# A graph layer's Strassen stage: four products share two PSUM banks, a copy is dropped, and five sums move forward

**Profile.** The page is one execution under the profiler, slowest core; times in us unless marked ns, Lnnn a source line. Parts: engine busy times, 40 slices in busy tenths (PEclk is TensorE's granted clock), DMA queues, the critical chain, the costliest instruction groups (busy, mean ns, idle before and its releaser), DMA issues.

```text
span 166.3 us, 2203 instructions
## 1 busy us (share of the span) xinstructions
PE 160.0 (96%) x729; PEld 133.5 (80%) x729; DVE 131.5 (79%) x260; ACT 94.7 (57%) x171; POOL 31.3 (19%) x57
## 2 busy tenths in 40 slices
PE   6899999999999999999999999999999799999992
PEld 5568888888888888888888999998888587888881
DVE  1597888988888898699960999999999999956302
ACT  3856888888888927994052436338644736442000
POOL 5252555447545560000000000000000000000000
PEclk9999999999999999999999999999999999999999
DMA  5999999999995000000000980004000030003303
GB/s 164 399 405 412 399 412 415 407 413 407 404 296 142 0 0 0 0 0 2 4 21 16 328 339 4 0 0 163 0 2 4 0 126 0 0 0 128 126 4 126
DMA packets 8313, 25.22 MB, mean 152 GB/s; under 512 B 899, under 2 KB 2179, under 8 KB 8301
## 3 DMA queue, kind: packets, MB, share of 16 engines
q1 hardware_dynamic: 7869, 24.38, 38.9%
q10 hardware_dynamic: 432, 0.69, 1.2%
HBM read 22.14 MB, written 2.77 MB: 150 GB/s over the span
## 4 chain that ended last, share of the span: by engine, by line
PE 79%; DVE 13%; DMA 3%; issue 2%; SPq 0%; ACT 0%; DVEq 0%
PE bank L911 48%; PE bank L956 28%; DVE ring L695 5%; DMA AT<-in_adj_t_dram 3%; DVE AT L751 2%; DVE x_res L765 2%; PE bank L1002 1%; DVE x_res L754 1%; PE bank L963 1%; DVE AT L745 1%; PE bank L965 1%; DVE t_odd L732 1%; DVE ring L652 1%; ACT ring L429 0%; DVE S L576 0%
## 5 line engine op out<-in xcount | busy, mean ns | idle before, releaser
L911 PE MATMUL bank<-g,ring 128*128 128x512 f32 (+1 forms) x352 | 80.2, 390 | 0.0
L911 PEld LDWEIGHTS bank<-g,ring 128*128 128x128 f32 (+1 forms) x352 | 66.0, 188 | 14.2 <-issue 0.4
L429 ACT CAST ring<-AT 128x512 fp32r<-128x512 f32 (+1 forms) x49 | 28.0, 587 | 29.1 <-PE bank L956 24.9
L956 PE MATMUL bank<-ring,z 128*128 128x330 f32 (+1 forms) x210 | 39.5, 347 | 0.0
L956 PEld LDWEIGHTS bank<-ring,z 128*128 128x128 f32 x210 | 35.3, 189 | 3.6
L695 DVE TENSOR_TENSOR ring<-AT,ring 128x512 fp32r<-128x512 f32 (+1 forms) x45 | 27.7, 641 | 2.3 <-ACT ring L429 2.2
L765 DVE TENSOR_TENSOR x_res<-x_res,bank 128x512 f32<-128x512 f32 (+1 forms) x16 | 9.6, 633 | 8.4 <-PE bank L956 8.4
L336 POOL TENSOR_TENSOR power<-base,neg_half 128x2 f32<-128x2 f32 (+1 forms) x11 | 13.9, 1260 | 9.7 <-DVE base L607 9.7
L956 PE MATMUL bank<-ring,t_odd 128*128 128x512 f32 x60 | 14.2, 393 | 0.9 <-DVE x_res L765 0.9
L956 PE MATMUL bank<-ring,t_even 128*128 128x512 f32 x60 | 14.3, 392 | 0.0
L956 PEld LDWEIGHTS bank<-ring,t_odd 128*128 128x128 f32 x60 | 11.2, 188 | 3.7 <-issue 1.3
(11 more groups left out here) (82 smaller groups left out, 139.2 us busy)
## 6 DMA issues: line engine op xcount, KB each, us to landing
S<-in_adj_dram SPq DMA_DIRECT2D x9, 677.0 KB, 8.1
AT<-in_adj_t_dram SPq DMA_DIRECT2D x9, 677.0 KB, 9.3
x_in<-in_x_dram SPq DMA_DIRECT2D x11, 256.0 KB, 6.6
x_res<-in_x_t_dram SPq DMA_DIRECT2D x1, 2708.0 KB, 9.2
out_t_dram<-x_res SPq DMA_DIRECT2D x8, 256.0 KB, 2.1
out_t_dram<-x_res SPq DMA_DIRECT2D x4, 165.0 KB, 2.1
S<-in_adj_dram SPq DMA_DIRECT2D x1, 512.0 KB, 6.2
AT<-in_adj_t_dram SPq DMA_DIRECT2D x1, 512.0 KB, 6.9
```

What stands on the lines that cost most here:

```text
L429: nc.scalar.copy(piece(q)[:, 0, 0:cols.stop - cols.start], AT[:, k, cols]).then_inc(heads, 1)
L911: return nc.tensor.matmul(dst, stationary, rhs[0:r, parts[1], :], start=first, stop=final)
L956: last = nc.tensor.matmul(dst[:, cols], stationary(parts[0]), moving[:, parts[1], cols], start=first and parts == (0, 0), stop=final and p ...
```

**Starting point.**

- Time, median of 3 runs: 167.82 us (167.79 to 168.29)
- The profiled execution: 167.99 us, span 166.3 us
- TensorE (PE) busy: 160.0 us, 96% of the span
- VectorE (DVE) busy: 131.5 us, 79%
- ScalarE (ACT) busy: 94.7 us, 57%
- GpSimd (POOL) busy: 31.3 us, 19%
- Chain that ended last, by engine: PE 79%, DVE 13%, DMA 3%, issue 2%

**Reference program.**

```python
def _L0_gnn_ref(x, Coefficient2, A):
    adj = adjacent_mat((A_c + A_c.T) * 0.5)   # adds eye, scales rows and columns by deg ** -0.5
    y = Coefficient2 @ adj                    # Coefficient2 is adj again, as the layer is called
    return y @ x
x = x + _L0_gnn_ref(relu(layernorm(x)), adj, adj)
```

**Modification.** The first part: product six gathers on top of product one in banks 0 and 1, product seven on top of these, and product four on top of all three. VectorE adds the two banks to `x_res` after P1, P6, P7 and P4, so the sums that need product one have it. Product two, which gathered on top of product one, opens banks 2 and 3 by itself, and the tail of its quarter goes there. Before, ScalarE copied product one to SBUF (`p1_copy`) and VectorE added the copy to three quarters of the result (`add_p1`, two banks wide each time); the copy, its buffer and these adds go. P6 now waits for the adds of P1's banks (`p1_added`), where P2 waited for the copies.

The second part: `make_s1`, five sums of `AT` blocks, is issued after the second of stage two's three columns, where it was issued after the third.

The third part: `subtract_tails` is issued after P5's pieces, where it was issued between P7's. The address of `t_even` and `t_odd` is rounded up to 128 bytes instead of 64.

```diff
-        t_at = g_at + -(-DB * N * 4 // 64) * 64
+        t_at = -(-(g_at + DB * N * 4) // 128) * 128
-        p1_copy = sb("p1_copy", [P, 2, PIECE], f32)
 ...
# ScalarE
-            def copy_p1(j):
-                act.wait_ge(p1_done, j + 1)
-                nc.scalar.copy(p1_copy[:, j, :], bank[j][:, :]).then_inc(p1_copied, 1)
 ...
-            head_p6(0)
-            head_p6(1)
-            copy_p1(0)
-            head_p6(2)
-            copy_p1(1)
-            head_p6(3)
-            head_p6(4)
+            for k in range(HB):
+                head_p6(k)
 ...
# VectorE
-            def add_p1(j0, cols):
-                nc.vector.tensor_tensor(x_res[:, j0:j0 + 2, cols], x_res[:, j0:j0 + 2, cols], p1_copy[:, :, :],
-                                        ALU.add).then_inc(p1_added, 1)
 ...
-            for k in range(HB):
-                make_s1(k)
+                if i == NB - 1:
+                    for k in range(HB):
+                        make_s1(k)
 ...
             for k in range(HB):
                 rest_piece(P6 + k, k, M1)
                 make_s3(k)
-            dve.wait_ge(p1_copied, 2)
-            add_p1(2, M1)
+                if 0 < k < 3:
+                    dve.wait_ge(p1_done, k)
+                    add_bank(bank[k - 1][:, :], k - 1, M1, p1_added)
             rest_tail_piece(TAIL_11, M1)
-            rest_piece(P7, 0, M1)
-            rest_piece(P7 + 1, 1, M1)
-            add_p1(2, M2)
-            subtract_tails()
-            for k in range(2, HB):
+            for k in range(HB):
                 rest_piece(P7 + k, k, M1)
             rest_tail_piece(TAIL_2, M2)
             for j in range(2):
                 dve.wait_ge(p6_done, j + 1)
-                dve.wait_ge(p1_added, 1)
-                add_bank(bank[2 + j][:, :], 2 + j, M1, p6_added)
+                add_bank(bank[j][:, :], 2 + j, M1, p6_added)
 ...
                 dve.wait_ge(c11_done, j + 1)
-                add_bank(bank[j][:, :], j, M1, result)
+                dve.wait_ge(p1_added, j + 1)
+                add_bank(bank[2 + j][:, :], j, M1, result)
 ...
             rest_t(t_even, t24[:, 1], 3)
-            add_p1(0, M2)
 ...
-                dve.wait_ge(p1_added, 2)
-                add_bank(bank[2 + j][:, :], 2 + j, M2, p7_added)
+                add_bank(bank[j][:, :], 2 + j, M2, p7_added)
 ...
+            subtract_tails()
             rest_tail_piece(TAIL_12, M1)
 ...
-                dve.wait_ge(p1_added, 3)
-                add_bank(bank[2 + j][:, :], j, M2, result)
+                add_bank(bank[j][:, :], j, M2, result)
# TensorE
             strassen(0, P1, of_z(0, 0), True, p1_done)
-            strassen(0, P2, of_z(1, 0), False, None, free=(p1_copied, 0))
+            strassen(2, P2, of_z(1, 0), True, None)
-            strassen(2, P6, of_t(t_even), True, p6_done)
+            strassen(0, P6, of_t(t_even), False, p6_done, free=(p1_added, 0))
 ...
-                with_tail(bank[j][:, :], TAIL_11, PIECE, j, False, True, True).then_inc(c11_done, 1)
+                with_tail(bank[2 + j][:, :], TAIL_11, PIECE, j, False, True).then_inc(c11_done, 1)
-            strassen(2, P7, of_t(t_odd), False, p7_done, free=(p6_added, 0))
+            strassen(0, P7, of_t(t_odd), False, p7_done, free=(p6_added, 0))
 ...
-            strassen(2, P4, of_t(t_even), False, c21_done, free=(p7_added, 0), tail=(TAIL_2, 0))
+            strassen(0, P4, of_t(t_even), False, c21_done, free=(p7_added, 0), tail=(TAIL_2, 0))
```

More of the change, by code:

```diff
@@ L191, in graph_layer @@
         c12_done = sem("c12_done")
-        p1_copied = sem("p1_copied")
         p1_added = sem("p1_added")
```

**Forecast.** TensorE was taken to set the end in stage three; 1.08 us from the wait before product seven and perhaps 0.2 from a later one, called 1.2 us, gave 166.6 us, range 166.2 to 167.5.

**Effect.** New time over old: 0.9913, so faster.

The changed kernel takes 166.61 us (median of 5 runs, 166.43 to 166.78) against 167.90 us (median of 5, 167.79 to 168.29): ratio 0.9913, 95% interval 0.9902 to 0.9924. It is faster by about 0.9%.

The account below looks back on a forecast made before the run.

Parts of the forecast that it names:

- The wait goes, 1.08 us: Before product seven, TensorE's 0.91 us idle wait ends, gaining 1.31 less one matmul step of 0.23, or 1.08 us.
- VectorE's queue is shorter by 2.5 us: Ahead of product six's bank adds, VectorE has about 2.5 us less work; they could start near 129.1 instead of 131.58.
- Product six's new wait costs nothing: Product six's wait on product one's adds costs nothing: the first add ends near 120.3, product six starts at 123.53.
- The early first sums bring little: Moving the first sums into an idle stretch brings little, as VectorE later waits for ScalarE's heads anyway; no size given.
- ScalarE's copies of product one were off the path: ScalarE's copies of product one were not on the path that sets the time; no size given.
- Perhaps 0.2 more from a later small wait: In stage three, a later small wait of the same kind was to give perhaps 0.2 us more.

**Why the prediction was right.**

**The main cause.** The forecast was 166.6 us, and 166.61 us came out. The mechanism was right; that the figures meet to 0.01 us is luck, as the kernel before measured 167.90 us instead of the 167.82 us from which the forecast took off 1.2 us, and the runs of the kernel after spread over 0.35 us. Before the change TensorE stood still before product seven, since the banks it needed were still to be added to the result by VectorE, which had a queue of other work. In the trace the stretch from the tail matmuls behind product six to product seven fell from 2.01 to 0.93 us, 1.08 us of a measured gain of 1.29 us between the medians (the ratio's interval is 0.8 to 1.0% of the time). The remaining gain is taken up below. The Trainium skill, "Perfetto Trace Analysis", under "Optimization Strategy", says to look for the gaps on the engine being optimized and to find what blocks execution there. The trace agrees: the one idle gap of 0.91 us between matmuls in this stretch, with VectorE's adds as releaser, was that place.

**The wait goes, 1.08 us.** Forecast 1.08, measured 1.08. The price was sound, as it was the distance of two matmul starts less one matmul step, and not the 0.91 us of idle time.

**VectorE's queue is shorter by 2.5 us.** That was the forecast for what the change takes off VectorE ahead of its adds of product six's banks. The adds came 2.29 us earlier, counted from product one's first matmul. The difference is that durations of neighbouring VectorE instructions overlap a little in the trace: an add of the copy lasts 1.22 us, but the next instruction starts 1.13 or 1.14 us after it begins (123.77 to 124.90 us, 126.77 to 127.91). Start to start, the two adds of the copy and the two subtractions took 1.13 + 1.14 + 1.20 us, and the two new adds take 1.19, so 2.28 us.

**Which part did it.** The forecast added the parts up and didn't ask which of them was enough. With the adds brought forward by 1.09 us a wait of 0.06 us was left, with 1.22 us none, and two parts of the change reach that. With the two tail subtractions moved and nothing else changed the kernel took 166.79 us (ratio 0.9923) and had no wait. With them put back into the changed kernel it took 166.59 us, with 0.06 us of wait; there the regrouping did it, beside the early first sums and the new address, as these two alone left an idle gap of 0.97 us (0.91 before) and the time at 168.01 us, ratio 1.0004. The regrouping by itself was not run. So the regrouping of four products in two banks, the largest part of the edit, could end the wait but wasn't needed for it. From product one's first matmul to near the end of product three the trace shows 1.54 us gained, and 1.28 us of them with the tail move alone; the new address on top brought 0.10 us more, and the regrouping, with the early first sums, the last 0.16 us, a small wait before product four. That is too small for the times to show: with the tail move and the new address alone the kernel took 166.68 us.

**Product six's new wait costs nothing.** Product six now waits for VectorE's adds of product one's banks. Right: these adds started at 119.77 and 121.76 us, took 0.68 us each, and product six started at 123.73.

**The early first sums bring little.** Right: with these five sums put back to their old place the kernel took 166.56 us. The time freed on VectorE is lost again in waits for the heads, the casts that ScalarE writes as TensorE frees slots: between 95 and 103 us VectorE of the changed kernel stands idle behind them for 1.40 us and three times 0.35 us. With or without the early sums it starts the rest of product two's third piece 0.38 us ahead of product one's first matmul.

**ScalarE's copies of product one were off the path.** Right: with the copies kept and only the tail subtractions moved, the wait was gone all the same.

**"Perhaps 0.2 more from a later small wait".** The medians moved 0.21 us beyond the 1.08 us, but that agreement is partly luck. In the trace the stretch gained 0.46 us beyond it, and the reason given covers only a part. The wait before product four gave 0.12 us, and the first step of product seven, 0.31 us behind a wait and 0.24 without, another 0.07. The largest term the forecast did not price: with the address of the z sums (`t_even`, `t_odd`) put back 64 bytes lower, no longer a multiple of 128, the four products that take their weights from there were slower by 0.03 to 0.08 us each, 0.25 us together. That kernel took 166.80 us, and each of its runs was above all runs of two kernels with the new address on the same chip (166.28 to 166.65 us). The shares depend on the order: on top of the tail move alone the address brought 0.10 us, as the four tail matmuls ahead of product four then took 0.10 us longer.

**What to carry to other kernels.**

When an engine's wait is to be ended by relieving another, work out how much relief the wait needs and look for the cheapest part that gives it: here moving two subtractions, whose results were first read some 15 us later, did what a regrouping of banks did for the wait. Beyond that amount more relief is slack, as the engine in question then waits for the other. Price a queue by start-to-start distances, not by durations, and price every line of a diff, an address included.

**What the runs showed of the hardware.**

The address of a matmul's weights in SBUF changed its pace a little. With `t_even` and `t_odd` at a multiple of 64 bytes that is not one of 128, 30 matmuls of 128 x 512 took 6.86 to 6.88 us; at a multiple of 128 they took 6.80 us, in products five and six of all eight traces. The weight loads themselves show the same 188 ns in the traces before and after, and what in the chip makes the difference was not tried. Products with z as weights, which starts at a multiple of 128 in every kernel, kept their pace (13.62 us for 60 matmuls in all eight traces, so 6.81 us for 30), and the granted clock was 0.999 to 1.0 of full speed in all of them. Only these two addresses were tried.
